# Criss-cross attention: V kept in two orders, wider x loads, and the next image's first loads moved into the last row pass

### Which function is being tuned?

```python
def criss_cross(q, k, v):
    e_row = einsum('bchw,bchi->bihw', q, k)
    e_col = einsum('bchw,bcjw->bjhw', q, k)      # the pixel itself is masked here
    attn = softmax(concatenate([e_row, e_col], axis=1), axis=1)
    a_row, a_col = attn[:, :w], attn[:, w:]
    return einsum('bihw,bchi->bchw', a_row, v) + einsum('bjhw,bcjw->bchw', a_col, v)

n = group_norm(x, 32)
q, k, v = Wq n + bq, Wk n + bk, Wv n + bv        # 64, 64 and 512 channels
return x + criss_cross(q, k, v)
```

### Which lines change?

The four images are unrolled in every engine's program. V is stored twice: once grouped by four rows, read by the column pass as before, and once by column, so that eight rows of a chunk lie together (4 KB) for the row pass. x is loaded eight rows at a time into two pairs of tiles, one of which uses the feed tiles' memory; the statistics loads also take eight rows of half the channels. In the last chunk of an image the loads for the first eight rows of the next one are issued between the feeds of the row pass, DVE makes the parts of its first group half-way through that pass, and the weights are read when the last readers of their two feed tiles are done.

```diff
@@ -51,6 +51,7 @@
     UR = 8
+    V_PAD = 8
@@ -66,7 +67,8 @@
-        v_dram = nc.dram_tensor("v_scratch", [H, KC, W, 2 * P], F16).ap()
+        v_dram = nc.dram_tensor("v_scratch", [NG, KC, R, W, 2 * P], F16).ap()
+        v_rows_dram = nc.dram_tensor("v_rows_scratch", [KC, W, H + V_PAD, 2 * P], F16).ap()
         WLEN = 2 * KC * C + 2 * KC * P
@@ -104,13 +106,13 @@
         b32 = region_b[:].bitcast(F32)
-        x_tile = [b32[:, s * KC * PIX:(s + 1) * KC * PIX].rearrange("p (k n) -> p k n", k=KC) for s in range(NS)]
+        x_pair = [t.rearrange("p (k n) -> p k n", k=KC) for t in (b32[:, 0:NS * KC * PIX], feed_tiles[:])]
...
-        v_tile = [region_b[:, o + s * XT:o + (s + 1) * XT].rearrange("p (r k t c) -> p r k t c", r=R, k=KC, t=2)
+        v_tile = [region_b[:, o + s * XT:o + (s + 1) * XT].rearrange("p (k r t c) -> p k r t c", r=R, k=KC, t=2)
                   for s in range(NS)]
@@ -252,6 +255,7 @@
         FEED_USES = [len(range(t, len(FEEDS), FEED)) for t in range(FEED)]
+        ROWS_BEGUN = FEEDS.index(("v", 0, 0)) + FEED + 1
         BANK_ALL = BANK_PROJ + BANK_SCORE + BANK_ATT
@@ -282,10 +286,8 @@
-            if NB > 1:
-                with eng.Fori(0, NB - 1) as b:
-                    body(b, True)
-            body(NB - 1, False)
+            for b in range(NB):
+                body(b, b < NB - 1)
@@ -320,7 +322,8 @@
                 sp.wait_ge(stat_free[s], b * NI + i + 1)
-                sp.dma_start(stat_tile[s], x_pix[b + 1][:, :, bass.ds((i * NS + s) * PIX, PIX)]
+                sp.dma_start(stat_tile[s].rearrange("p k n -> p (k n)").rearrange("p (k n) -> p k n", k=KC // 2),
+                             x_pix[b + 1][:, s * KC // 2:(s + 1) * KC // 2, lanes_at(i * NS * PIX, NS * PIX)]
                              ).then_inc(stat_in[s], 16)
@@ -338,28 +341,40 @@
+            def x_load(b, i, q):
+                if not isinstance(i, int):
+                    for s in range(NS):
+                        sp.wait_ge(parts_ready[s], b * NI + i)
+                for half in range(2):
+                    ks = slice(half * KC // 2, (half + 1) * KC // 2)
+                    at = PIX if isinstance(i, int) and i == 0 else 0
+                    sp.dma_start(x_pair[q][:, ks, at:NS * PIX],
+                                 x_pix[b][:, ks, lanes_at(i * NS * PIX + at, NS * PIX - at)]).then_inc(x_in[q], 16)
+
+            def x_heads(b):
+                sp.dma_start(x_pair[0][:, :, 0:PIX], x_pix[b][:, :, 0:PIX]).then_inc(x_head, 16)
+                x_load(b, 0, 0)
+
+            def weights():
+                sp.dma_start(region_w[:], w_dram).then_inc(w_in, 16)
+
             def image(b, more):
-                def x_load(i, s):
-                    sp.wait_ge(parts_ready[s], b * NI + i + 1)
-                    sp.dma_start(x_tile[s], x_pix[b][:, :, bass.ds((i * NS + s) * PIX, PIX)]).then_inc(x_in[s], 16)
-
-                x_load(0, 0)
-                for s in range(S):
-                    sp.wait_ge(att_done[s], b * KC * 2 * NT + 1)
-                sp.wait_ge(x_added, (b * KC + 1) * NG)
-                sp.dma_start(region_w[:], w_dram).then_inc(w_in, 16)
-                x_load(0, 1)
+                if b == 0:
+                    x_heads(0)
+                    weights()
+                    x_load(0, 1, 1)
                 if more:
-                    stat_load(b, 0, 0)
-                with sp.Fori(1, NI) as i:
-                    x_load(i, 0)
-                    if more:
-                        stat_load(b, i - 1, 1)
-                    x_load(i, 1)
-                    if more:
-                        stat_load(b, i, 0)
+                    for s in range(NS):
+                        stat_load(b, 0, s)
+                with sp.Fori(1, NI // 2) as j:
+                    for q in range(2):
+                        x_load(b, j * 2 + q, q)
+                        if more:
+                            for s in range(NS):
+                                stat_load(b, j * 2 + q - 1, s)
                 if more:
-                    stat_load(b, NI - 1, 1)
+                    for s in range(NS):
+                        stat_load(b, NI - 1, s)
@@ -370,14 +385,16 @@
                 for s in range(NS):
-                    sp.wait_ge(v_stored[s], 16 * NI * (b + 1) + 16)
+                    sp.wait_ge(v_stored[s], 32 * NI * (b + 1) + 32)
                 sp.wait_ge(logit_done, (b * 2 + 1) * UNITS)
                 stand(sp, "sp")
-                with sp.Fori(0, KC) as c:
+                def fill(c, turn):
                     m = b * KC + c
...
+                        if turn and at == ROWS_BEGUN:
+                            x_heads(b + 1)
                         t = at % FEED
@@ -388,13 +405,35 @@
                         if kind == "v":
-                            chunk = v_dram[:, bass.ds(c, 1)].rearrange("h a w n -> h (a w) n")
-                            src = chunk.rearrange("h w n -> w h n") if d == 0 else chunk
-                            sp.dma_start(v_feed[t].rearrange("p r t c -> p r (t c)"), src[:, rows]
-                                         ).then_inc(feed_in[t], 16)
+                            if d == 0:
+                                src = v_rows_dram[lanes_at(c, 1), :, rows].rearrange("a w r n -> (a w) r n")
+                            else:
+                                src = v_dram[:, lanes_at(c, 1), :, rows].rearrange("g a r w n -> g (a r) (w n)")
+                            sp.dma_start(v_feed[t].rearrange("p r t c -> p (r t c)"), src).then_inc(feed_in[t], 16)
                         else:
...
                                          x_chunk[b][c][:, rows, :]).then_inc(feed_in[t], 16)
+
+                    if turn:
+                        for kind, d, u in [FEEDS[max(range(t, len(FEEDS), FEED))] for t in range(IN_W)]:
+                            last = u * PER + PER - 1
+                            if kind == "v":
+                                sp.wait_ge(att_done[last % S], step_done(m, d, last))
+                            else:
+                                sp.wait_ge(x_added, (m + 1) * NG + last + 1)
+                        weights()
+                        for s in range(S):
+                            sp.wait_ge(att_done[s], step_done(m, 0, NG - S + s))
+                        sp.wait_ge(x_added, (m + 2) * NG)
+                        x_load(b + 1, 1, 1)
+
+                if more:
+                    with sp.Fori(0, KC - 1) as c:
+                        fill(c, False)
+                    fill(KC - 1, True)
+                else:
+                    with sp.Fori(0, KC) as c:
+                        fill(c, False)
@@ -405,30 +444,33 @@
-                def group(i, s):
+                def group(j, q, s):
+                    i = j * 2 + q
                     n = b * NI + i
                     base = (b * (NG - 1) + i * NS + s - 1) * 2 * KC
-                    pool.wait_ge(x_in[s], 16 * n + 16)
+                    wide = x_pair[q][:, :, s * PIX:(s + 1) * PIX]
+                    pool.wait_ge(x_in[q], 32 * (b * NI // 2 + j) + 32)
...
-                for s in range(1, NS):
-                    group(0, s)
-                with pool.Fori(1, NI) as i:
-                    for s in range(NS):
-                        group(i, s)
+                for q, s in ((0, 1), (1, 0), (1, 1)):
+                    group(0, q, s)
+                with pool.Fori(1, NI // 2) as j:
+                    for q in range(2):
+                        for s in range(NS):
+                            group(j, q, s)
@@ -675,8 +717,11 @@
                         act.wait_ge(bank_free[r], b * BANK_ALL + i * NS + s + 2)
-                    act.dma_start(v_dram[lanes_at((i * NS + s) * R, R)].rearrange("r k w c -> w (r k) c"),
-                                  v_tile[s].rearrange("p r k t c -> p (r k) (t c)")).then_inc(v_stored[s], 16)
+                    rows = lanes_at((i * NS + s) * R, R)
+                    act.dma_start(v_rows_dram[:, :, rows].rearrange("k w r n -> w k (r n)"),
+                                  v_tile[s].rearrange("p k r t c -> p k (r t c)")).then_inc(v_stored[s], 16)
+                    act.dma_start(v_dram[lanes_at(i * NS + s, 1)].rearrange("g k r w c -> w (g k r) c"),
+                                  v_tile[s].rearrange("p k r t c -> p (k r) (t c)")).then_inc(v_stored[s], 16)
@@ -689,10 +734,10 @@
                             store(*before)
-                        act.wait_ge(v_stored[s], 16 * n + 16)
+                        act.wait_ge(v_stored[s], 32 * n + 32)
                         for r in range(R):
                             act.wait_ge(v_done, V_AHEAD + g * R + r + 1)
-                            nc.scalar.activation(v_tile[s][:, r, :, 0, :],
+                            nc.scalar.activation(v_tile[s][:, :, r, 0, :],
                                                  bank4[:, r].rearrange("p (k c) -> p k c", k=KC),
@@ -857,20 +903,26 @@
-            def image(b, more):
-
```

(57 more changed lines are left out.)

### Where does the old version spend its time?

The page is one execution under the profiler, slowest core; times in us unless marked ns, Lnnn a source line. Parts: engine busy times, 40 slices in busy tenths (PEclk is TensorE's granted clock), DMA queues, the critical chain, the costliest instruction groups (busy, mean ns, idle before and its releaser), DMA issues.

```text
span 3862.7 us, 75490 instructions
## 1 busy us (share of the span) xinstructions
PE 3008.3 (78%) x25884; PEld 1993.7 (52%) x25884; DVE 2048.3 (53%) x3144; ACT 1279.8 (33%) x3168; POOL 2214.6 (57%) x2068
## 2 busy tenths in 40 slices
PE   0799987656599997866669999686667999976666
PEld 0344446656444444755544444475554444466555
DVE  8666678222266668622246666852224555583222
ACT  0233337222133334722203333562222333373222
POOL 0799860444489994044459999214447998803444
PEclk9999998787799999988779999888789999988888
DMA  9677741999967772299987777059996555318999
GB/s 378 217 240 230 231 139 38 352 356 348 360 213 238 236 237 77 98 371 361 366 303 236 237 236 224 27 196 363 362 366 235 156 152 153 119 38 285 362 365 348
DMA packets 777332, 951.33 MB, mean 246 GB/s; under 512 B 29536, under 2 KB 554848, under 8 KB 776544
## 3 DMA queue, kind: packets, MB, share of 16 engines
q1 hardware_dynamic: 475120, 680.59, 52.5%
q10 hardware_dynamic: 302064, 268.74, 20.2%
HBM read 678.71 MB, written 270.53 MB: 246 GB/s over the span
## 4 chain that ended last, share of the span: by engine, by line
PE 59%; DMA 20%; DVE 7%; POOL 4%; ACT 4%; issue 3%; SPq 1%; DVEq 0%; ACTq 0%; POOLq 0%
PE banks L474 53%; DMA feed_tiles<-v_scratch 10%; DMA feed_tiles<-x_dram 5%; POOL region_c L452 4%; DVE region_b L938 3%; DMA out_dram<-region_c 2%; DMA region_a<-x_dram 2%; ACT region_c L761 2%; DVE region_c L956 2%; PE banks L499 1%; PE banks L561 1%; PE banks L562 1%; SPq L396 1%; PE banks L593 1%; PE banks L559 1%
## 5 line engine op out<-in xcount | busy, mean ns | idle before, releaser
L474 PE MATMUL banks<-region_w,region_b 128*128 128x512 f16 x6144 | 1406.5, 379 | 5.1 <-issue 5.1
L452 POOL TENSOR_TENSOR region_c<-region_c,feed_tiles 128x512 f32<-128x512 f32 x352 | 437.4, 1266 | 1165.6 <-ACT region_c L761 947.3
L474 PEld LDWEIGHTS banks<-region_w,region_b 128*128 128x128 f16 x6144 | 595.9, 98 | 716.7 <-issue 38.1
L1032 DVE SCALAR_TENSOR_TENSOR region_c<-banks,region_c 128x512 f32<-128x512 f32 x512 | 353.3, 692 | 1030.5 <-PE banks L474 584.0
L474 PE MATMUL banks<-region_a,feed_tiles 128*128 128x128 f16 x4224 | 372.8, 266 | 321.2 <-DMA feed_tiles<-v_scratch 320.5
L420 POOL TENSOR_SCALAR region_b<-region_b,vectors 128x512 f32<-128x512 f32 x496 | 564.2, 1149 | 25.7 <-POOL region_b L415 25.7
L695 ACT ACTIVATE region_b<-banks 128x512 f16<-128x512 f32 x512 | 306.9, 599 | 818.1 <-PE banks L474 818.1
L908 DVE SCALAR_TENSOR_TENSOR region_b<-banks,region_b 128x512 f16<-128x512 f32 x512 | 352.5, 688 | 407.3 <-ACT region_b L695 403.3
L474 PE MATMUL banks<-region_b,region_w 128*128 128x128 f16 (+1 forms) x3840 | 514.4, 294 | 67.8 <-DVE region_b L873 44.9
L424 POOL TENSOR_TENSOR region_b<-region_b 128x512 f16<-128x512 f32 x496 | 559.9, 1160 | 10.4
L415 POOL TENSOR_SCALAR region_b<-region_b,vectors 128x512 f16<-128x512 f32 x496 | 375.0, 770 | 296.6 <-DMA region_b<-x_dram 154.2
(11 more groups left out here) (119 smaller groups left out, 3673.7 us busy)
## 6 DMA issues: line engine op xcount, KB each, us to landing
region_b<-x_dram SPq DMA_DIRECT2D x224, 1024.0 KB, 7.6
feed_tiles<-v_scratch SPq DMA_DIRECT2D x336, 512.0 KB, 7.8
v_scratch<-region_b ACTq DMA_DIRECT2D x128, 1024.0 KB, 8.8
out_dram<-region_c ACTq DMA_DIRECT2D x256, 512.0 KB, 6.4
region_w<-v_scratch SPq DMA_DIRECT2D x176, 512.0 KB, 7.7
feed_tiles<-x_dram SPq DMA_DIRECT2D x176, 512.0 KB, 9.2
region_w<-x_dram SPq DMA_DIRECT2D x80, 512.0 KB, 8.6
region_a<-x_dram SPq DMA_DIRECT2D x16, 2048.0 KB, 15.3
```

The costliest lines, as they stand in the source:

```text
L452: nc.gpsimd.tensor_tensor(part, part, x_feed[t][:, u % PER * PIX:(u % PER + 1) * PIX], ALU.add).then_inc(x_added, 1)
L474: last = pe.matmul(dst, left[a](k), right[c](k), start=(at == 0), stop=(at == len(passes) - 1))
L1032: nc.vector.scalar_tensor_tensor(out=part, in0=bank4[:, s].rearrange("p (r n) -> p r n", r=R), scalar=ATT_DOWN, in1=part, op0=ALU.mult, op ...
```

### How long did it take before?

| | us |
|---|---|
| median of 3 runs (3860.81 to 3869.48) | 3860.85 |
| the profiled execution, its own time | 3864.48 |
| span of its profile | 3862.7 |
| PE busy | 3008.3 (78%) |
| POOL busy | 2214.6 (57%) |
| DVE busy | 2048.3 (53%) |
| ACT busy | 1279.8 (33%) |
| chain that ended last: PE | 59% of the span |
| chain that ended last: DMA | 20% of the span |

### Faster or slower?

Change in run time: -1.3%.

The changed kernel takes 3811.45 us (median of 4 runs, 3807.61 to 3816.87) against 3862.13 us for the kernel before (3860.81 to 3869.48 in the same comparison): a ratio of 0.9866, with a 95% interval of 0.9847 to 0.9885. That is 51 us faster; 127 had been forecast, and the time lies above the forecast's range. The profiled execution took 3808.57 us, with a span of 3806.8 us.

What follows compares the result with a forecast made beforehand. Row passes were taken as bound by a full DMA, column passes and projection by PE. From 3861 us, 112 for row passes and 11 for turns came off, about 3738, stated as 3735 us, range 3665 to 3800.

Steps and rivals of the forecast that it cites:

- The row pass is full of DMA: Row pass, three quarters of an attention chunk: DMA full at share 1.06 and 391 GB/s, PE working 34.6 of 66 us.
- Seven us per row pass: Row pass: V in large packets saves 7.3 us, taken as 7, in each of 16 row passes, 112 us together.
- the price of a small packet: Row pass, queue 1: 28.7 ns of engine time per small V packet, so eight take 230 ns against 164 for one large.
- The price of the large packet: 164 ns per 4 KB packet, from the statistics reads of the start, used for the 2323 large packets of queue 1.
- Some 4 us saved at each turn: Three turns between images: early loads and head parts save some 4 us net each, 11 us together.
- the gap: Turn between images: PE idle from 1982.0 to 1994.5 us, most of that 12.5 us removable by early loads and head parts.
- PE's pause of 12.5 us: Each of three turns: PE stops at 1982.0 and restarts at 1994.5 us; most of this was to go.
- 8.7 us for the early loads: Turn: 3.4 MB of heads and weights enter a full DMA at 391 GB/s, costing 8.7 us.
- The second store costs nothing in projection: Projection, PE-bound: storing V twice raises 234 to 312 GB/s, under 388; no stall expected, or a few us.
- The forecast's strongest rival: Memory gives about 390 GB/s whatever the piece, row passes gain nothing, late stores cost projection 128 us: 3978 us; slower had 0.06.

### Why was the prediction wrong: right in direction, 51 us where 127 were forecast?

**The main cause.** The kernel became faster because V reaches the row pass in 4 KB pieces instead of 512-byte ones while the DMA is the limit there: with V stored once and the rest of the change kept, it took 3875.9 us instead of 3811.5, so this part is worth 64 us. The early turn, that is the next image's first loads and DVE's first parts moved into the last row pass, took 13 us of that back: with it undone alone, the kernel took 3798.2 us. 64 less 13 is the measured 51. By this subtraction unrolling and the wider loads come out at nothing; they were not run by themselves.

**"The row pass is full of DMA" was right.** With every second store of the result left out, and the other transfers as they were, a row pass fell from 57.5 to 49.7 us; the removed 4.2 MB are 10.1 us at 415 GB/s. With x read for half of the channels the same bytes saved next to nothing, but the DMA stayed full there: the DMA share was 1.03, at 376 GB/s. That run narrowed its transfers to 64 partitions, and the loads took 45 us of engine time per MB instead of 40; why is open.

**"Seven us per row pass" was too much: the step that failed is the price of a small packet.** The forecast set eight small packets at 230 ns against 164 ns for a large one, 66 ns apart, and counted 14208 small packets in a row pass. Two things were wrong. The first is the count: "under 2 KB" takes in the 788 packets under 512 B, so there were 13420 pieces of 512 B, and some 2580 large packets on the loads' queue instead of 2323. With these the forecast's own steps give 27.3 ns for a small packet, 54 ns apart and 5.7 us per row pass instead of 7.3. The second is that packets' own times were taken as time of the engines. In that row pass they added up to a share of 1.06, so packets on one engine overlapped, and their times were longer than what each took of the engine. The run with V stored once gives 64.4 us x 16 engines / (16 row passes x 2048 groups of eight) = 31 ns apart, or 41 ns if only the 1586 groups pay that the 61 us read of its row pass hold; the run that cut x into small pieces instead (3883.0 us) gives 35 or 46 ns. Per row pass these are 4.0 and 4.5 us. Whether the overlap makes up all of the difference from 54 ns is not shown. The price of the large packet was near: at the flat 415 GB/s of the changed row pass it takes 16 x 4096 B / 415 GB/s = 158 ns.

The difference of the two rates, 391 and 415 GB/s over 25.3 MB, gives 3.7 us without any price, close to what the runs showed. Most of this stood already in the trace of the kernel before. Its row pass from 1832 to 1898 us, in 40 slices:

```profile
GB/s 243 344 389 394 383 403 406 363 417 364 409 396 385 419 349 415 388 393 398 368 385 409 399 401 384 405 360 372 399 377 417 388 383 423 422 425 412 430 415 422
```

From the third slice to the 33rd, while pieces of 512 B are read, the mean is 391 GB/s; in the last six slices no such piece is read any more, but V for the next column pass, in larger ones, and the mean is 421. 25.8 MB at either rate are 4.7 us apart.

The Trainium skill, *DMA: Bandwidth & Descriptors*, section "Why small descriptors are slow (HBM only)", names two costs of small pieces. One is a fixed overhead of about 3 cycles per packet, beside 32 bytes moved per cycle; an estimate from this one alone is 8 x (16 + 3) = 152 cycles against 128 + 3 = 131, or 16% more. The runs show 31 to 46 ns on 158 ns, 20 to 29% more: the same direction, and somewhat more than the estimate.

**"Some 4 us saved at each turn" was wrong in sign: the step that failed is the gap.** At the turn from one image to the next the forecast took PE's pause of 12.5 us as what could be saved, less 8.7 us for the early loads. PE's pause did fall, to 1.6 us. But this program lets ACT write to the accumulator's memory only when the last result has landed, 8.9 us after DVE's last add, and neither loads nor parts change that. The kernel before showed this wait in its timeline, at the turn that the forecast read:

```profile
1991.93 0.20 ACT L661 ACTIVATE vectors<-vectors 128x1 f32<-128x1 f32 x1 [72.24 <-DMA out_dram<-region_c]
...
1994.48 1.89 PE L474 MATMUL banks<-region_b,region_w 128*128 128x512 f16 x4 [12.53 <-DVE region_b L873]
```

ACT was released only 2.5 us before PE, which waited for DVE's head parts, began. With every second store left out, the last one among them, the time from the last add to ACT's first eviction, 9.3 us in the changed kernel, fell to 4.8. Nor was PE's pause the same at all three turns, as the forecast had it: it was 12.8 and 12.5 us at the two turns inside the hardware loop and 7.8 us at the turn out of it. With the early turn undone alone, in the unrolled program, it was 9.7 to 10.1 us.

From the last add to ACT's first eviction the early turn saves 4.4 us (13.7 to 9.3), and some 2 us more in the first groups of projection, a stage of 415.1 against 417.3 us. Against that, the last row pass became 9.2 us longer, 66.7 against 57.5. With loads early but head parts late it lasted 61.8 us, so the loads cost 4.2 us and DVE's parts, by subtraction, 5.0. The forecast had 8.7 us for the loads and nothing for the parts; that the two sums are close is luck. Net that is 9.2 - 4.4 - 2.2 = 2.6 us per turn by the profiles, 8 for the three turns; the medians put it at 13 us, and the runs of each of the two kernels lie some 9 us apart.

**"The second store costs nothing in projection" was right.** 312 GB/s had been forecast, 307 was measured, at a share of 0.91; PE stayed busy, and the stage lasted 415.1 us in the last three images, against 416 to 420.5 before.

**The forecast's strongest rival, a memory that gives 390 GB/s whatever the piece,** was wrong: with large pieces the row pass ran at 415 GB/s.

**The sum.** 3738 us had been forecast before rounding, 3811 was measured. Of the 73 us between, 16 x (7 - 4.0) = 48 are the row pass's price, of which the count makes 16 x (7 - 5.7) = 21, and 11 + 13 = 24 are the turn.

### What carries over to other kernels?

Where the DMA is the limit, compare rates (bytes over time) of a stretch with small pieces and one without, and do not add up packets' own times when the share passes 1. Counts of packets "under" a size take in all smaller ones. Before work is moved ahead of a boundary, list every wait that ends there, side by side: only what the last of them leaves can be gained, and what is moved into a full stage is paid there, in loads and in engine time that holds buffers.

### What did the runs show that was not expected?

DVE's head parts took 9.9 us beside POOL's adds, in the changed kernel's timeline, where the same three groups of instructions take 6.1 us (1.91, 1.91 and 2.29) with the early turn undone, when POOL is at rest during the first two.

```profile
1932.92 3.81 DVE L913 TENSOR_SCALAR region_b<-region_b,vectors 128x512 f16<-128x512 f32 x4
1936.76 2.86 DVE L917 TENSOR_SCALAR region_b<-region_b,vectors 128x512 f32<-128x512 f32 x4
1939.66 3.23 DVE L920 TENSOR_TENSOR region_b<-region_b 128x2048 f16<-128x2048 f32 x1
```

The Trainium skill, *Trainium Architecture — The Big Picture*, section "What this means for kernel authors", says that DVE and GpSimd share one pair of ports to SBUF under an exclusive lock. The lengths above agree with that; no run here sets the ports apart from other causes.

The 415 GB/s of the changed kernel's row pass lie above the limit of about 358 GB/s that the Trainium skill, *DMA: Bandwidth & Descriptors*, section "Where 436 GB/s comes from", gives for transfers between HBM and SBUF. The section works that limit out as half of what a memory gives to two cores, and this kernel runs on one core; the measurement decides.

At the end of the hardware loop over the images time was lost. In the timeline of the kernel before, DVE idles 5.4 us between its last add and the first head part, and the profile shows nothing that it waited for; at the other turn inside the loop it is 5.7 us, and 0.7 us at the turn out of it. In the unrolled kernel with the early turn undone it is 1.9, 0.4 and 0.4 us.

```profile
1982.06 0.69 DVE L1032 SCALAR_TENSOR_TENSOR region_c<-banks,region_c 128x512 f32<-128x512 f32 x1 [0.59 <-PE banks L474]
1988.16 1.92 DVE L866 TENSOR_SCALAR region_b<-region_b,vectors 128x512 f16<-128x512 f32 x4 [5.40 <-issue]
```

From the last add to ACT's first eviction it took 16.9 and 15.9 us at the two turns inside the loop and 12.2 us at the turn out of it. That the jump is the reason was not tried by itself.
